# First-stage order, in-place normalisation, and per-head score waits in a graph attention and cross attention kernel

**Profiler page.** How to read it: one execution, slowest core, us unless ns; L and a number is a source line. 1 busy time by engine, 2 the same in 40 slices (tenths; PEclk the granted TensorE clock), 3 DMA queues, 4 the chain that set the end, 5 groups by cost and what they waited for, 6 DMA issues and landing times.

```text
span 355.6 us, 6464 instructions; the slowest of 8 cores (351.6 to 355.6 us)
## 1 busy us (share of the span) xinstructions
PE 297.9 (84%) x2480; PEld 261.0 (73%) x2480; DVE 255.3 (72%) x551; ACT 202.1 (57%) x290; POOL 81.5 (23%) x93
## 2 busy tenths in 40 slices
PE   0277389449889999999999999956999999999876
PEld 0256268349789999998999999844577677678666
DVE  1734637996999999998999966666777777743572
ACT  1122125757777777878788885114567676677150
POOL 4201380996000000000000000040599000000120
PEclk9996859969999999999999999988999999999999
DMA  6986003163474333232330000004300000000000
GB/s 127 228 199 191 10 0 89 57 228 131 141 186 141 129 133 124 79 112 104 135 133 18 2 0 2 1 2 114 121 2 3 2 2 1 2 2 3 0 0 31
DMA packets 14162, 26.52 MB, mean 75 GB/s; under 512 B 3762, under 2 KB 11826, under 8 KB 12082
## 3 DMA queue, kind: packets, MB, share of 16 engines
q1 hardware_dynamic: 14132, 26.11, 24.0%
HBM read 25.85 MB, written 0.26 MB: 73 GB/s over the span
## 4 chain that ended last, share of the span: by engine, by line
PE 61%; DVE 20%; ACT 7%; issue 6%; DMA 2%; POOL 2%; DVEq 0%; ACTq 0%; POOLq 0%
PE pa L521 17%; PE pt L436 11%; PE pa L619 8%; PE pq L436 5%; PE pq L606 5%; PE pq L457 4%; ACT edge L756 3%; DVE edge_mask L894 3%; PE pt L568 2%; DMA x_in_rows<-in_x 2%; PE pt L556 2%; PE pt L697 2%; DVE normed L871 2%; PE pa L706 2%; DVE ring L992 2%
## 5 line engine op out<-in xcount | busy, mean ns | idle before, releaser
L521 PE MATMUL pa<-proj_a,weight_a 128*128 128x256 f32 x256 | 75.7, 296 | 6.9 <-issue 6.9
L521 PE MATMUL pa<-proj_b,weight_a 128*128 128x256 f32 x256 | 73.0, 285 | 0.0
L521 PE MATMUL pa<-proj_a,weight_b 128*128 128x256 f32 x256 | 73.0, 285 | 0.0
L521 PEld LDWEIGHTS pa<-proj_a,weight_a 128*128 128x128 f32 x256 | 49.7, 194 | 7.1 <-issue 7.1
L521 PEld LDWEIGHTS pa<-proj_b,weight_a 128*128 128x128 f32 x256 | 49.7, 194 | 0.0
L521 PEld LDWEIGHTS pa<-proj_a,weight_b 128*128 128x128 f32 x256 | 49.6, 194 | 0.0
L915 DVE TENSOR_TENSOR weight_b<-pq,weight_a 128x1024 fp32r<-128x1024 f32 x32 | 39.1, 1222 | 6.3 <-ACT weight_a L748 5.7
L820 ACT ACTIVATE ring<-ring,least 128x1024 f32<-128x1024 f32 x32 | 37.0, 1159 | 7.2 <-DVE least L992 7.2
L394 POOL TENSOR_TENSOR brstd<-own_var,minus_half 128x1 f32<-128x1 f32 x16 | 8.8, 552 | 133.9 <-DVE own_var L945 133.9
L748 ACT CAST weight_a<-pq 128x1024 fp32r<-128x1024 f32 x32 | 32.5, 1016 | 12.1 <-PE pq L436 11.8
L992 DVE CUSTOM_DVE_ANT_0 ring<-pq,mask,least 128x512 f32<-128x512 f32 x48 | 33.3, 747 | 7.8 <-PE pq L606 7.8
(11 more groups left out here) (164 smaller groups left out, 555.0 us busy)
## 6 DMA issues: line engine op xcount, KB each, us to landing
adj_in<-in_adj SPq DMA_DIRECT2D x16, 1024.0 KB, 5.0
x_in_rows<-in_x SPq DMA_DIRECT2D x4, 512.0 KB, 10.5
x_tile<-in_x SPq DMA_DIRECT2D x16, 128.0 KB, 2.4
w<-in_L_gnn_W SPq DMA_DIRECT2D x2, 1024.0 KB, 7.7
w<-in_L_gnn_W SPq DMA_DIRECT2D x1, 256.0 KB, 5.7
att<-in_L_gnn_attn SPq DMA_DIRECT2D x2, 128.0 KB, 7.1
target_rows<-in_L_gnn_h_target SPq DMA_DIRECT2D x1, 256.0 KB, 7.7
wk<-in_L_gnn_Wk SPq DMA_DIRECT2D x1, 256.0 KB, 3.3
```

Of the source, the lines that this page charges most:

```text
L521: last = pe.matmul(pa[:, t % 2, 0:D], weights[:, h, k * P:(k + 1) * P], rows[:, j, :], start=(j == 0 and i == 0), stop=(j == NT - 1 and i ...
```

**Timings so far.**

| | before |
|---|---|
| median of 3 runs | 357.51 us (356.94 to 357.62) |
| profiled execution | 357.45 us |
| span of its slowest core (core 5) | 355.6 us |
| span of the 8 cores | 351.6 to 355.6 us |
| busy PE / DVE / ACT / POOL | 297.9 / 255.3 / 202.1 / 81.5 us |
| chain that ended last | PE 61%, DVE 20%, ACT 7%, issue 6% |

**Reference program.**

```python
# x: 2048 x 256, adj: 2048 x 2048 int32, nodemask: 2048
h = relu(layernorm(x))
# layer 0: graph attention over adj
g = h @ W
s1, s2 = g @ attn[:256, 0], g @ attn[256:, 0]
e = leaky_relu(s1[:, None] + s2[None, :], 0.2)
e = where(adj > 0, e, -9e15)
x = x + elu(softmax(e, axis=1) @ g)
h = relu(layernorm(x))
# layer 1: cross attention, 8 heads of 32, h as source, h_target as target
hs, ht = layer_norm(h) * scale1 + bias1, layer_norm(h_target) * scale1 + bias1
q, k, v = (ht @ Wq + bq) / sqrt(32), hs @ Wk + bk, hs @ Wv + bv
probs = softmax(where(adj != 0, q @ k.T, -1e30))      # per head
ht = layer_norm(ht + (probs @ v) @ Wo + bo) * scale2 + bias2
x = x + ht + gelu(ht @ W1) @ W2
```

**Patch.** In stage A the normalised rows are written over the rows of x, where they had a ring of four tiles. ScalarE copies the two score columns out ahead of the high part, which VectorE did. The calls of stage A are laid out one by one on TensorE, ScalarE and VectorE: projections come between turnings, and the statistics of a group come ahead of the normalisation of the one before it. The adjacency buffer has three slots, and the mask of the core's own rows is a call of its own, later in a step; at step 0 the scores of tile 2 come behind the first low part. At the end of stage B the score rounds 2 and 3 wait for VectorE head by head and their first heads are sent sooner, all four early rounds are done before stage C, four filler products are added at step 16, and the last copy of values comes behind the first exponential.

```diff
 X_SLOTS = 4
+ADJ_SLOTS = 3
 POST = 9
...
 LEAD_ROUNDS = 4
-EARLY_ROUNDS = 3
+EARLY_ROUNDS = 4
...
         graph = ExitStack()
-        adj_in = sb("adj_in", [P, 2, N], I32, graph)
+        adj_in = sb("adj_in", [P, ADJ_SLOTS, N], I32, graph)
         edge_mask = sb("edge_mask", [P, N], BF16, graph)
...
         w0 = sb("w0", [P, KC, AUG], scope=a_only)
-        normed, att, junk = sb("normed", [P, 4, D], scope=a_only), sb("att", [P, 2, D], scope=a_only), sb("junk", [P, D], scope=a_only)
+        att, junk = sb("att", [P, 2, D], scope=a_only), sb("junk", [P, D], scope=a_only)
         wk, wv, wq = (sb(n, [P, KC, D], scope=a_only) for n in ("wk", "wv", "wq"))
...
-        B_mask, B_least, B_leaky, B_exp, B_T, B_a, B_b, B_av = sems("B_mask B_least B_leaky B_exp B_T B_a B_b B_av")
+        B_mask, B_own, B_least, B_leaky, B_exp, B_T, B_a, B_b, B_av = sems("B_mask B_own B_least B_leaky B_exp B_T B_a B_b B_av")
...
-        def masks_before(t):
-            return t + min(t, TT)
         def real(u):
...
             def load_adj(t):
-                after(sp, B_mask, masks_before(t - 1) if t >= 2 else 0)
-                sp.dma_start(adj_in[:, t % 2, :], adj[t * P:(t + 1) * P, :]).then_inc(adj_loaded[t], 16)
+                after(sp, B_mask, t - ADJ_SLOTS + 1)
+                if ADJ_SLOTS <= t < ADJ_SLOTS + TT:
+                    sp.wait_ge(B_own, t - ADJ_SLOTS + 1)
+                sp.dma_start(adj_in[:, t % ADJ_SLOTS, :], adj[t * P:(t + 1) * P, :]).then_inc(adj_loaded[t], 16)
...
             load_row(bkr, bk, bias_in)
-            for t in range(2, NT):
+            load_adj(2)
+            for t in range(3, NT):
                 load_adj(t)
-                if t > X_SLOTS:
-                    load_x(t - 1)
+                if t > X_SLOTS + 1:
+                    load_x(t - 2)
                 if t == 6:
...
                         sp.dma_start(dst[:], v.rearrange("(a d) -> a d", a=1).broadcast_to([P, D])).then_inc(late_in, 16)
+            load_x(NT - 2)
             load_x(NT - 1)
...
             biases()
-            pool.wait_ge(A_normed, NT)
+            pool.wait_ge(A_turned, PAIRS)
             pool.wait_ge(A_proj, PAIRS)
...
                     for c in range(KC):
-                        last = turn(pt[:, p % 2, c * 2 * P + t % 2 * P:c * 2 * P + (t % 2 + 1) * P], normed[:, t % 4, c * P:(c + 1) * P])
+                        last = turn(pt[:, p % 2, c * 2 * P + t % 2 * P:c * 2 * P + (t % 2 + 1) * P], x_in_rows[:, t, c * P:(c + 1) * P])
                 last.then_inc(A_turned, 1)
...
                 after(pe, A_low, p - 1)
-                after(pe, A_scores, p - 1)
                 for t in (2 * p, 2 * p + 1):
...
-            def keep_warm(products):
+            def keep_warm(to, products):
                 for _ in range(products):
-                    pe.matmul(pq[:, 1, 0:D], ident[:], ident[:, 0:1].broadcast_to([P, D]), start=True, stop=True)
+                    pe.matmul(to, ident[:], ident[:, 0:1].broadcast_to([P, D]), start=True, stop=True)
...
-            def score_round(n):
+            def score_heads(n, heads, apart=False):
                 if 0 <= n < ROUNDS:
...
                         pe.wait_ge(E_key, (r + 1) * BLK // 2)
-                    after(pe, C_least, n * QUAD)
-                    for i in range(QUAD):
+                    if not apart:
+                        after(pe, C_least, n * QUAD)
+                    for i in heads:
                         here = slice(i * HD, (i + 1) * HD)
+                        if apart:
+                            pe.wait_ge(C_least, (n - 1) * QUAD + i + 1)
                         pe.matmul(score_bank(i), queryT[here, m, t * P:(t + 1) * P], keyT[here, m, r * BANK:(r + 1) * BANK], start=True, stop=True).then_inc(C_qk, 1)
+            def score_round(n):
+                score_heads(n, range(QUAD))
...
             pe.wait_ge(ident_made, 1)
-            groups = NT // XG
-            for g in range(groups + 2):
-                if g < groups:
-                    turn_pair(2 * g)
-                    turn_pair(2 * g + 1)
-                if 1 <= g <= groups:
-                    project_pair(2 * g - 2)
-                    project_pair(2 * g - 1)
-                if g >= 2:
-                    spread_group(g - 2)
+            def turn_group(g):
+                turn_pair(2 * g)
+                turn_pair(2 * g + 1)
+            turn_group(0)
+            project_pair(0)
+            project_pair(1)
+            turn_group(1)
+            project_pair(2)
+            turn_group(2)
+            project_pair(3)
+            spread_group(0)
+            project_pair(4)
+            turn_group(3)
+            project_pair(5)
+            spread_group(1)
+            project_pair(6)
+            project_pair(7)
+            spread_group(2)
+            spread_group(3)
             turn_biases()
...
                 weigh(s, 0)
+                if s == NT + 1:
+                    score_heads(2, (0, 1), apart=True)
                 if s % 2:
...
                     project_values((s - 4) // 2)
-                if s >= NT - 1:
+                if s in (NT - 1, NT):
                     score_round(s - (NT - 1))
+                if s == NT:
+                    pe.wait_ge(E_bent, NT - 1)
+                    pe.wait_ge(E_straight, NT - 1)
+                    keep_warm(pa[:, 0, 0:D], 4)
+            score_heads(2, (2, 3), apart=True)
+            score_heads(3, (0,), apart=True)
             project_values(PAIRS - 1)
+            score_heads(3, (1, 2, 3), apart=True)
...
             pe.wait_ge(late_in, LATE)
-            keep_warm(2)
+            keep_warm(pq[:, 1, 0:D], 2)
             for t in range(TT):
...
                 last.then_inc(D_attn, 1)
-            keep_warm(4)
+            keep_warm(pq[:, 1, 0:D], 4)
             for t in range(TT):
...
             def high_pair(p):
-                act.wait_ge(A_scores, p + 1)
-                act.copy(proj_a[:, 2 * p:2 * p + 2, :], pq[:, p % 2, :].rearrange("p (t d) -> p t d", d=BANK)[:, :, 0:D]).then_inc(A_high, 1)
+                both = pq[:, p % 2, :].rearrange("p (t d) -> p t d", d=BANK)
+                act.wait_ge(A_proj, p + 1)
+                act.copy(s12[:, 2 * p:2 * p + 2, :], both[:, :, D:AUG]).then_inc(A_scores, 1)
+                act.copy(proj_a[:, 2 * p:2 * p + 2, :], both[:, :, 0:D]).then_inc(A_high, 1)
...
-            groups = NT // XG
-            for g in range(groups + 2):
-                if g < groups:
-                    for p in (2 * g, 2 * g + 1):
-                        act.wait_ge(A_turned, p + 1)
-                        act.activation(hT[:, :, p * 2 * P:(p + 1) * 2 * P], pt[:, p % 2, :].rearrange("p (c n) -> p c n", c=KC), ACT.Relu).then_inc(A_hT, 1)
-                if 1 <= g <= groups:
-                    high_pair(2 * g - 2)
-                    high_pair(2 * g - 1)
-                if g >= 2:
-                    copy_row(g - 2)
+            def relu_group(g):
+                for p in (2 * g, 2 * g + 1):
+                    act.wait_ge(A_turned, p + 1)
+                    act.activation(hT[:, :, p * 2 * P:(p + 1) * 2 * P], pt[:, p % 2, :].rearrange("p (c n) -> p c n", c=KC), ACT.Relu).then_inc(A_hT, 1)
+            relu_group(0)
+            high_pair(0)
+            high_pair(1)
+            relu_group(1)
+            high_pair(2)
+            relu_group(2)
+            high_pair(3)
+            copy_row(0)
+            high_pair(4)
+            relu_group(3)
+            high_pair(5)
+            copy_row(1)
+            high_pair(6)
+            high_pair(7)
+            copy_row(2)
+            copy_row(3)
             act.wait_ge(key_value_in, 64)
...
-            copy_values(PAIRS - 1)
             def exponentiate(u, half):
...
                 exponentiate(n, 0)
+                if n == 0:
+                    copy_values(PAIRS - 1)
                 copy_even(n - 1, 2)
...
                 for t in range(g * XG, (g + 1) * XG):
-                    if t >= 4 and t % 2 == 0:
-                        dve.wait_ge(A_turned, (t - 4) // 2 + 1)
-                    dve.tensor_scalar(normed[:, t % 4, :], x_in_rows[:, t, :], mv[:, t, 0:1], rstd[:, t:t + 1], ALU.subtract, ALU.mult).then_inc(A_normed, 1)
+                    dve.tensor_scalar(x_in_rows[:, t, :], x_in_rows[:, t, :], mv[:, t, 0:1], rstd[:, t:t + 1], ALU.subtract, ALU.mult).then_inc(A_normed, 1)
...
-            def take_pair(p):
+            def low_pair(p):
                 both = pq[:, p % 2, :].rearrange("p (t d) -> p t d", d=BANK)
-                dve.wait_ge(A_proj, p + 1)
-                dve.tensor_copy(s12[:, 2 * p:2 * p + 2, :], both[:, :, D:AUG]).then_inc(A_scores, 1)
                 dve.wait_ge(A_high, p + 1)
...
                     after(dve, B_least, t)
-                    dve.tensor_scalar(edge_mask[:], adj_in[:, t % 2, :], 0, MASKED, ALU.is_le, ALU.mult).then_inc(B_mask, 1)
-                    if t < TT:
```

(39 more changed lines are left out.)

**Effect.** Run time went down by 7.1%.

| | before | after |
|---|---|---|
| median of 5 runs | 357.51 us | 331.86 us |
| ratio | 1 | 0.9293 (95% interval 0.927 to 0.9316) |
| span of the slowest core (core 5 in both) | 355.6 us | 330.6 us |
| span of the 8 cores | 351.6 to 355.6 us | 327.8 to 330.6 us |

Four of the five runs of after lie between 331.5 and 332.45 us; the fifth, 359.82 us, was disturbed, and the comparison leaves it out. The kernel is 25.7 us faster; 337.5 with a range of 331 to 344 had been forecast, so the time lies inside the range, 0.9 us from its lower end.

A forecast was written before the change was run, and what follows sets the result against it. Until the score row is complete, a relay between TensorE, ScalarE and VectorE was taken to bound the kernel, not one engine. First stage 15, fill 2 and drain 3 us sum to 20: 357.5 becomes 337.5 us, range 331 to 344.

The forecast's parts named there:

- The idle time of the first stage: First stage: TensorE's idle time gets used by the new order of calls, so the score row is complete 15 us sooner.
- The granted clock: First stage: a granted clock above 0.83 and 0.75 would gain some 3 us more, not counted in the sum.
- shifts as a block: Graph stage: nearly full on TensorE, it moves earlier whole, with its adjacency loads and bias chain; no loss in the sum.
- The fill: Start of the graph stage: own mask and third tile's scores, 2.29 us each on VectorE, move behind; 2 us counted, not 4.6.
- The drain: End of the graph stage: the first exponential's first head can go before the last values; 3 us.
- The strongest way to a slower time: Denser work lowers the graph stage's granted clock, some 160 us of it, to 0.75: 53 us lost, 391 us; slower 0.03.

**Why the forecast held, and which of its terms were off.**

**The main cause.** The order of the calls in the first stage. Before, TensorE turned and projected four tiles and waited while VectorE worked through products, statistics and normalisation: 15.7 us of TensorE were idle between the end of the attention weights and the complete score row, at a granted clock of 0.82. With projections laid between the turnings and the statistics a group ahead, 0.4 us are idle, at a clock of 1.00 (a share of full speed), and the row is complete at 36.9 us instead of 60.5 on the slowest core, 20.9 us sooner in the median core. With only this order put back, the kernel lost 20.8 of its 25 us again (352.3 us, on a chip where the kernel before took 356.3), with TensorE waiting 16.0 us for normalised rows; the kernel before with the new first stage alone took 337.1 us there. In-place rows and scores on ScalarE, kept with the old order, left the row where it was (last copy at 56.7 us instead of 56.4). Whether the new order would work without them was not tried.

**The idle time of the first stage, forecast at 15 us: right.** It went from 15.7 to 0.4 us on the slowest core. The idle time of TensorE could be counted straight from the busy times of the windows.

**The granted clock, left outside the sum at "some 3 us more": the step that was mis-sized.** The forecast priced the low clock as a side effect that might go away. It was the second part of the same cause: the same 124 records of TensorE took 23.20 us at a clock of 1.00 where they had taken 30.59 at 0.82, so 7.4 us and not 3. That the gaps make the low clock was shown by filling them in the kernel before with 23 products that compute nothing: the clock rose from 0.82 to 0.85 on every core to 0.93 in the median core, and the kernel became 3.7 us faster, with the order of the stage as it was. The Trainium skill, in "TensorE: Matmul & The Clock Gate", section "What's actually happening", says that the array runs at 1.2 or 2.4 GHz and that a gate sets this by how busy it has lately been; by that rule, filling the gaps had to raise the granted clock, and the trace agrees with it (0.93 against 0.82 to 0.85).

**The graph stage "shifts as a block": this step failed, by 2.5 us in the median core and by 5.5 on the slowest.** Its body became longer, 146.7 us instead of 144.1 in the median core and 150.0 instead of 144.5 on core 5, all of it between the first and the second tile: on core 1 that step is 12.4 us where it was 9.9, and the next ones are 9.3 to 9.4 us in both kernels. It was not the earlier start that made it longer. The kernel before with the new first stage alone shifted by as much and kept a body of 143.8 us; the changed kernel with the old order of the first stage, whose row is complete as late as before, had the longer body all the same (146.2 us). So it comes with the changes to the masks, the scores and the adjacency buffer, which no run took apart. Windows of core 1 over just this step, first before and then after (us, then busy TensorE, weight loads, VectorE, ScalarE, GpSimd, then the clock, DMA share, GB/s):

```profile
80.70:90.60 9.90, 7.95 (x67) 7.51 (x66) 9.21 (x16) 6.83 (x9) 2.34 (x6) 1.00 0.31 106
```

```profile
59.10:71.50 12.40, 9.51 (x67) 9.06 (x66) 10.65 (x20) 6.86 (x9) 6.58 (x9) 0.86 0.97 262
```

The same 67 records of TensorE take 9.51 us instead of 7.95, so 1.6 of the 2.5 us are the granted clock, 0.86 instead of 1.00; the other 0.9 are idle time of TensorE, 2.9 us instead of 2.0. On core 5 a third thing stands in the step: GpSimd's bias chain ends at 66.7 us, when the first tile's normalisation already wants GpSimd, and VectorE waits 3.42 us for it. With the first tile's root moved ahead of the value bias, the kernel took 330.97 us, which can't be told apart from the changed kernel: five cores had a shorter step, and the three that still had a clock of 0.86 set the end. Taking GpSimd's wait away was therefore not enough. What makes the clock fall on some cores there and not on others, behind gaps of the same 2 us, stays open.

**The fill, forecast at 2 us from moving the masks: right in itself, about 1 us net.** From the score row to the first exponential of the graph stage the median core gained 2.1 us, but 2.5 went back in the longer body. The kernel with the new first stage alone needed 18.4 us from the row to the first product, the whole change 14.8, so 3.6 us came from the masks moved behind, with the third buffer; 2.9 of it went back in the body. The two were not tried apart. A collision also ate into it: the first score pass of VectorE took 3.55 us on core 5 and at least 3.54 on every core, where it had taken 2.29, as it now ran beside GpSimd's conversion of the node rows, which had been long done before. With the new first stage alone that pass took 4.4 to 4.6 us, 2.1 more than before, and the fill was 2.2 us longer.

**The drain, forecast at 3 us: 4.6 us in the median core, 2.6 on the slowest.** The mechanism was right: with score rounds waiting head by head, and their first heads ahead of the last values, the first exponential of the cross attention comes 12.4 us behind the last of the aggregation instead of 17.1. With the drain put back alone the kernel took 336.4 us on the chip where the changed kernel would take 331.1, 4.8 us more by the ratios. On core 5, from whose rows the 3 us were read, they were about right (16.6 us became 14.0). The filler products of the drain, the last copy of values and the score rounds were put back together, so their shares are not known.

**The strongest way to a slower time** was to be a lower granted clock in the whole graph stage, 391 us. The clock did fall in its body, but only for the length of the first tile: on core 1 it was 0.86 over the step above and 1.00 from there to the last exponential of the aggregation (71.5 to 205.7 us).

**Partly luck.** On core 5, from whose rows the forecast was added up, the first stage gave 23.6 us where the sum had 15, mostly because the clock stood outside the sum, and the body of the graph stage took 5.5 back where the sum had nothing. The two misses have opposite signs; with the first alone the sum would have come to about 329 us, below the range (an estimate: 337.5 less 8.6).

**What to carry to other kernels.**

Where the busiest engine waits in a relay, read the idle time and the granted clock of the same window together: a gap costs its own length and then a slower stretch behind it (15.3 us and 7.4 us here), and closing it returns both. Here freeing a buffer and moving a copy brought nothing to the first stage while the old order of calls stood; the new order brought 20.8 us. When the fill of a stage is made shorter, list what runs on the side engines with a fixed length of its own, and ask whether the stage's first use of that engine now comes before its end. Here GpSimd's bias chain ended 26 us behind the score row before and 28 to 30 us behind it after the change, and on core 5 the first tile wanted GpSimd 25 us behind the row. Pulling the whole stage forward did not bring them together: with the new first stage alone the first root started 1.8 to 3.0 us after the chain's end.

**What the runs showed of the hardware.**

GpSimd and VectorE can slow each other. On GpSimd the same copy of a bias row (128x256) took 0.92 us on core 1 and 2.87 us on core 5 of the changed kernel, the latter while VectorE ran score and mask passes, the former beside a pass over the value weights:

```profile
41.29 0.92 POOL L365 TENSOR_SCALAR bk_a<-bkr 128x256 fp32r<-128x256 f32 x1
```

```profile
44.50 2.87 POOL L365 TENSOR_SCALAR bk_a<-bkr 128x256 fp32r<-128x256 f32 x1
```

On VectorE the first score pass took 2.29 us on all eight cores of the kernel before, with GpSimd idle beside it. In the changed kernel GpSimd converts the node rows beside it (34.66 to 40.03 us on core 5), and it took 3.54 to 4.07 us. First core 5 before, then after, then GpSimd after:

```profile
60.53 2.29 DVE L906 CUSTOM_DVE_ANT_0 edge<-s_row,edge_mask 128x2048 f32<-128x2048 f32 x1 [0.53 <-ACT s_row L718]
```

```profile
36.89 3.55 DVE L941 CUSTOM_DVE_ANT_0 edge<-s_row,edge_mask 128x2048 f32<-128x2048 f32 x1 [1.03 <-ACT s_row L745]
```

```profile
34.66 5.37 POOL L386 TENSOR_SCALAR nodes<-node_rows_i 2x2048 fp32r<-2x2048 int32 x1
```

The Trainium skill, in "GPSIMD Engine Reference", section "1. Specifications", says that GpSimd shares its SBUF interfaces with VectorE, and that they contend when a VectorE instruction has two inputs in SBUF, the on-chip memory, or runs in a 2-port mode. The score pass has two such inputs, and its 3.55 us against 2.29 agree. Spans on GpSimd are rough in this profile, so its own numbers are taken only as the sign of it; that the 0.92 us stood beside a VectorE pass too shows that not every overlap costs.

TensorE's clock differs between cores that run the same program on the same chip: in the run with the first root moved ahead, behind gaps of 2.04 and 1.89 us, one core had a granted clock of 0.86 from 60 to 72 us and another 1.00, which made 1.4 us on 24 products and their two turnings (4.57 against 3.14). Three cores of that run had 0.86 there and five had 1.00.
